# Another order for the four engines' lists, with TensorE's narrow steps next to each other

## What was changed

The order of the calls in the four loops (GpSimd, TensorE, ScalarE, VectorE) is another, and the table `WIDE` goes with it; no step is added, dropped or altered. The turn of the loop begins at another place, so the item numbers are smaller by one. Below, the TensorE list is whole; of the other lists only some steps are shown.

```diff
@@ -380,9 +380,9 @@
         clear(nc, S.values())
 
 
-WIDE = (("bc_c", "mix", 3), ("k", "project", 2), ("qc", "project", 1), ("gate", "finish", 2), ("q", "project", 2),
-        ("kT", "inverse", 2), ("vT", "project", 2), ("oT", "finish", 5), ("bc_a", "mix", 2), ("vhat", "project", 2),
-        ("v", "project", 1))
+WIDE = (("qc", "project", 0), ("bc_c", "mix", 2), ("gate", "finish", 1), ("k", "project", 1), ("oT", "finish", 4),
+        ("vT", "project", 1), ("kT", "inverse", 1), ("bc_a", "mix", 1), ("vhat", "project", 1), ("v", "project", 0),
+        ("q", "project", 0))
 XQ, XK, XV = range(3)
 OUT_PIECES = 7
 NAMES = "qkv"
@@ -794,22 +794,22 @@
...
-            for j in range(slots + 5):
...
+            for j in range(slots + 4):
...
+                start_inverse(j)
+                place_inverse(j - 1)
...
+                place_turned(j - 1)
...
                 query_key(j - 1)
...
-                place_inverse(j - 1)
...
-                place_turned(j - 1)
...
-                start_inverse(j)
...
@@ -1125,69 +1125,69 @@
-            for j in range(slots + 5):
-                project(j - 2, XV, (3,))
-                spread(j - 3, "bc_c", 0, coef, bc_c)
-                write_state(j - 3, 3)
-                correct6(j - 3)
-                out_products(j - 3, 4)
-                products(j - 3, 6)
-                level_x(j - 2, 1)
-                project(j - 2, XK, (0,))
-                project_q_carry(j - 1)
-                gate_rows(j - 2)
-                out_products(j - 3, 5)
-                read_state(j - 2, 0)
-                correct(j - 2, 1)
-                project(j - 2, XK, (1,))
-                project(j - 2, XQ, (0,))
-                solve(j - 2, 0)
-                out_products(j - 3, 6)
-                products(j - 2, 0)
-                level_x(j - 2, 2)
-                project(j - 2, XK, (2,))
-                project(j - 2, XK, (3,))
-                write_state(j - 2, 0)
-                correct(j - 2, 2)
-                products(j - 2, 1)
-                project(j - 2, XQ, (1,))
-                turn_features(j - 2)
-                read_state(j - 2, 1)
-                level_x(j - 2, 3)
-                project(j - 2, XQ, (2,))
-                project(j - 2, XQ, (3,))
-                turn_k(j - 2)
-                solve(j - 2, 1)
-                correct(j - 2, 3)
-                hidden(j - 2)
-                products(j - 2, 2)
-                turn_v(j - 2)
-                write_state(j - 2, 1)
-                turn_o(j - 5)
-                second_layer(j - 2)
-                level_x(j - 2, 4)
-                products(j - 2, 3)
-                spread(j - 2, "bc_a", 1, amp, bc_a)
-                out_products(j - 2, 0)
-                read_state(j - 2, 2)
-                correct(j - 2, 4)
-                products(j - 2, 4)
-                predict(j - 2)
-                solve(j - 2, 2)
-                out_products(j - 2, 1)
-                level_x5(j - 2)
+            for j in range(slots + 4):
+                solve(j - 2, 3)
+                project(j - 1, XQ, (3,))
+                project_q_carry(j)
+                spread(j - 2, "bc_c", 0, coef, bc_c)
+                out_products(j - 2, 5)
+                write_state(j - 2, 3)
+                level_x(j - 1, 1)
+                products(j - 2, 6)
-                write_state(j - 2, 2)
-                correct5(j - 2)
-                project(j - 1, XV, (0,))
-                out_products(j - 2, 2)
-                read_state(j - 2, 3)
-                project(j - 1, XV, (1,))
-                products(j - 2, 5)
-                solve(j - 2, 3)
-                project(j - 1, XV, (2,))
-                out_products(j - 2, 3)
-                level_x6(j - 2)
+                correct(j - 1, 1)
+                out_products(j - 2, 6)
+                read_state(j - 1, 0)
+                gate_rows(j - 1)
+                project(j - 1, XK, (0,))
+                project(j - 1, XK, (1,))
+                project(j - 1, XK, (2,))
+                solve(j - 1, 0)
+                project(j - 1, XK, (3,))
+                level_x(j - 1, 2)
+                products(j - 1, 0)
+                correct(j - 1, 2)
+                turn_o(j - 4)
+                write_state(j - 1, 0)
+                turn_features(j - 1)
+                turn_v(j - 1)
+                read_state(j - 1, 1)
+                products(j - 1, 1)
+                level_x(j - 1, 3)
+                hidden(j - 1)
+                correct(j - 1, 3)
+                turn_k(j - 1)
+                solve(j - 1, 1)
+                second_layer(j - 1)
+                level_x(j - 1, 4)
+                products(j - 1, 2)
+                correct(j - 1, 4)
+                out_products(j - 1, 0)
+                spread(j - 1, "bc_a", 1, amp, bc_a)
+                write_state(j - 1, 1)
+                predict(j - 1)
+                level_x5(j - 1)
+                products(j - 1, 3)
+                out_products(j - 1, 1)
+                correct5(j - 1)
+                read_state(j - 1, 2)
+                project(j, XV, (0,))
+                project(j, XV, (1,))
+                solve(j - 1, 2)
+                out_products(j - 1, 2)
+                products(j - 1, 4)
+                level_x6(j - 1)
+                project(j, XV, (2,))
+                write_state(j - 1, 2)
+                project(j, XV, (3,))
+                out_products(j - 1, 3)
+                read_state(j - 1, 3)
+                products(j - 1, 5)
+                correct6(j - 1)
+                project(j, XQ, (0,))
+                project(j, XQ, (1,))
+                out_products(j - 1, 4)
+                project(j, XQ, (2,))
@@ -1477,50 +1477,50 @@
...
-            for j in range(slots + 5):
...
-                take_w(j - 3, 3)
...
-                take_x6(j - 3)
-                take_raw(j - 2, XV)
...
-                take_x(j - 2, 1)
...
-                take_w(j - 2, 0)
...
-                take_x(j - 2, 2)
-                silu_of(j - 2, XV)
-                take_raw(j - 2, XK)
...
-                take_x(j - 2, 3)
...
-                take_raw(j - 2, XQ)
-                take_w(j - 2, 1)
...
-                silu_of(j - 2, XK)
...
+            for j in range(slots + 4):
...
-                take_x(j - 2, 4)
-                silu_of(j - 2, XQ)
...
                 take_w(j - 2, 2)
-                take_x5(j - 2)
...
+                take_x6(j - 2)
...
+                take_raw(j - 1, XV)
...
+                take_w(j - 2, 3)
...
+                take_raw(j - 1, XQ)
+                take_x(j - 1, 1)
...
+                silu_of(j - 1, XV)
+                take_x(j - 1, 2)
+                take_w(j - 1, 0)
...
+                take_raw(j - 1, XK)
...
+                silu_of(j - 1, XQ)
...
+                take_x(j - 1, 3)
...
+                take_w(j - 1, 1)
+                take_x(j - 1, 4)
...
+                silu_of(j - 1, XK)
...
+                take_x5(j - 1)
...
@@ -1826,65 +1826,65 @@
...
-            for j in range(slots + 5):
-                pick(j - 3, 4)
-                right_side(j - 3, 3)
...
-                scale_up(j - 3, 5)
-                invert(j - 2, 0)
-                turn_inverse(j - 2, 0)
...
-                new_state(j - 3, 3)
...
-                conv_tap(j - 2, XV, 0)
...
-                scale_up(j - 3, 6)
...
-                right_side(j - 2, 0)
-                invert(j - 2, 1)
-                conv_tap(j - 2, XV, 1)
-                turn_inverse(j - 2, 1)
-                conv_tap(j - 2, XV, 2)
-                pick(j - 2, 0)
-                scale_up(j - 2, 0)
...
-                new_state(j - 2, 0)
-                invert(j - 2, 2)
-                turn_inverse(j - 2, 2)
-                scale_up(j - 2, 1)
...
-                right_side(j - 2, 1)
-                conv_tap(j - 2, XK, 0)
-                pick(j - 2, 1)
-                conv_tap(j - 2, XK, 1)
-                conv_tap(j - 2, XK, 2)
-                invert(j - 2, 3)
-                conv_tap(j - 2, XQ, 0)
-                turn_inverse(j - 2, 3)
-                conv_tap(j - 2, XQ, 1)
-                scale_up(j - 2, 2)
-                new_state(j - 2, 1)
-                conv_tap(j - 2, XQ, 2)
...
-                pick(j - 2, 2)
-                scale_up(j - 2, 3)
...
-                invert(j - 2, 4)
+            for j in range(slots + 4):
                 pick(j - 2, 3)
-                right_side(j - 2, 2)
-                turn_inverse(j - 2, 4)
-                scale_up(j - 2, 4)
...
-                new_state(j - 2, 2)
...
+                pick(j - 2, 4)
+                invert(j - 1, 0)
+                right_side(j - 2, 3)
+                turn_inverse(j - 1, 0)
+                scale_up(j - 2, 5)
...
+                conv_tap(j - 1, XV, 0)
...
+                conv_tap(j - 1, XV, 1)
+                new_state(j - 2, 3)
+                conv_tap(j - 1, XV, 2)
...
+                conv_tap(j - 1, XQ, 0)
+                right_side(j - 1, 0)
...
```

(181 more changed lines are left out.)

19 lines of the change are left out of this document (removed).

## The program it belongs to

```python
q, k, v = (silu(short_conv(x @ W.T)) for W in (Wq, Wk, Wv))   # per head, 4 taps
beta, amp = two small MLPs of the error of k @ Wsv.T against v
g = -exp(A_log) * softplus(normalized(k) * amp + dt_bias)      # decay per key channel
def step(S, inp):
    q_t, k_t, v_t, g_t, b_t = inp
    S = S * exp(g_t)[..., None]
    kv = einsum('bhk,bhkv->bhv', k_t, S)
    delta = (v_t - kv) * b_t[..., None]
    S = S + k_t[..., None] * delta[..., None, :]
    return S, einsum('bhk,bhkv->bhv', q_t * scale, S)
out = (rmsnorm(o) * norm_w * sigmoid(gate)) @ Wo.T
```

## Where the time went without the edit

| | before |
|---|---|
| time, median of 3 runs | 1983.98 us (1981.7 to 1986.51) |
| the profiled execution | 1989.02 us |
| its span on the slowest core, the page's own | 1987.3 us |
| spans of the 8 cores | 1957.4 to 1987.3 us |
| TensorE (PE) busy | 1893.9 us, 95%, 40520 matmuls |
| VectorE (DVE) busy | 1580.8 us, 80% |
| ScalarE (ACT) busy | 1513.5 us, 76%, with 195 table loads of 250.2 us |
| GpSimd (POOL) busy | 592.7 us, 30% |
| DMA | 33.86 MB, mean 17 GB/s |
| granted clock, mean of core 0 | 0.961 |

### Profiler output for the unedited kernel

The page is one execution under the profiler, slowest core; times in us unless marked ns, Lnnn a source line. Parts: engine busy times, 40 slices in busy tenths (PEclk is TensorE's granted clock), DMA queues, the critical chain, the costliest instruction groups (busy, mean ns, idle before and its releaser), DMA issues. The chain is left out here.

```text
span 1987.3 us, 99671 instructions; the slowest of 8 cores (1957.4 to 1987.3 us)
## 1 busy us (share of the span) xinstructions
PE 1893.9 (95%) x40520; PEld 1315.8 (66%) x40520; DVE 1580.8 (80%) x4919; ACT 1513.5 (76%) x4874; POOL 592.7 (30%) x1177
## 2 busy tenths in 40 slices
PE   6978999999999999999999999999999999999997
PEld 3445776777776766767776767677676767676653
DVE  7837888789887979888897979887888889796523
ACT  3357888888878878888888888888888888787312
POOL 4203322333232333233332323332223333233201
PEclk9978999999989999999999999989999999998799
DMA  5000000000000000000000000000000000002001
GB/s 163 1 16 19 4 21 3 3 21 4 21 3 20 3 21 4 21 4 4 21 4 20 4 21 3 21 3 21 3 21 4 4 22 4 3 4 89 4 2 48
DMA packets 15981, 33.86 MB, mean 17 GB/s; under 512 B 2716, under 2 KB 5544, under 8 KB 15144
## 3 DMA queue, kind: packets, MB, share of 16 engines
q1 hardware_dynamic: 15240, 26.17, 4.1%
q10 hardware_dynamic: 288, 1.31, 0.2%
HBM read 25.11 MB, written 2.36 MB: 14 GB/s over the span
## 5 line engine op out<-in xcount | busy, mean ns | idle before, releaser
L833 PE MATMUL h_ps_wide<-yT,wqkv 128*128 128x512 f32 x1152 | 623.9, 640 | 4.5 <-ACT h_v L1226 2.3
L725 POOL COPY full<-h_N 32x128 f32<-32x128 f32 x256 | 104.3, 407 | 705.5 <-DVE h_N L1738 696.8
L1721 DVE TENSOR_TENSOR h_keys<-h_keys,h_decay_up 128x512 f32<-128x512 f32 x384 | 266.0, 693 | 13.1 <-PE h_ps_high L958 6.0
L1199 ACT ACT_TABLE_LOAD x195 | 250.2, 1283 | 3.4
L833 PEld LDWEIGHTS h_ps_wide<-yT,wqkv 128*128 128x128 f32 x1152 | 186.8, 194 | 74.5 <-issue 59.1
L1254 ACT ACTIVATE h_unread<-h_sq_e 128x128 f32<-128x128 f32 x512 | 152.0, 301 | 1.9
L1430 ACT COPY h_w<-h_ps_chain 128x128 f32<-128x128 f32 x256 | 67.1, 262 | 112.9 <-PE h_ps_chain L1071 110.5
L1760 DVE SCALAR_TENSOR_TENSOR h_rhs<-h_vT,h_beta,h_ps_chain 128x128 f32<-128x128 f32 x240 | 82.4, 343 | 87.2 <-PE h_ps_o L1061 55.4
L1547 DVE SCALAR_TENSOR_TENSOR h_v<-raw,conv_tab,h_v 128x512 f32<-128x512 f32 x192 | 141.9, 739 | 9.7 <-ACT h_v L1226 9.5
L1547 DVE SCALAR_TENSOR_TENSOR h_keys<-raw,conv_tab,h_keys 128x512 f32<-128x512 f32 x192 | 143.2, 746 | 5.9 <-ACT h_keys L1226 3.5
L958 PE MATMUL h_ps_low<-h_keys 128*32 128x16 f32 (+1 forms) x6656 | 141.6, 195 | 4.4 <-issue 3.1
(11 more groups left out here) (234 smaller groups left out, 4742.3 us busy)
## 6 DMA issues: line engine op xcount, KB each, us to landing
wqkv<-in_wq SPq DMA_DIRECT2D x16, 256.0 KB, 2.6
wqkv<-in_wk SPq DMA_DIRECT2D x16, 256.0 KB, 3.1
wqkv<-in_wv SPq DMA_DIRECT2D x16, 256.0 KB, 3.9
yT<-in_wo SPq DMA_DIRECT2D x1, 4096.0 KB, 13.5
f_x<-in_x SPq DMA_DIRECT2D x2, 1024.0 KB, 11.0
f_w<-in_ffn_w SPq DMA_DIRECT2D x4, 256.0 KB, 4.4
f_x<-in_x SPq DMA_DIRECT2D x4, 256.0 KB, 7.2
x<-in_x SPq DMA_DIRECT2D x1, 1024.0 KB, 14.5
```

What stands on the lines that cost most here:

```text
L725: a = pool.tensor_copy(full("inverse", j)[strip, :, strip], by_chunk(block_inverse(j), 32)[strip, :, :])
L833: mm = pe.matmul(out[:, :], M["wqkv"][:, n % 2, x, t * P:(t + 1) * P], M["yT"][:, t, i * TT:(i + 1) * TT], start=(t == 0), stop=(t == sh.k ...
L1199: nc.scalar.preload_act_table_set(name)
L1721: dve.tensor_tensor(both, both, by, ALU.mult).then_inc(Sm["scaled"], 1)
```

## Measured

The kernel now needs 4.0% more time.

The changed kernel takes 2062.98 us (median of 4 runs, 2049.84 to 2079.32) where the kernel before takes 1982.97 us (4 runs). The ratio is 1.0405, with a 95% interval from 1.0315 to 1.0494: 80 us slower, where 1942 us had been predicted.

A forecast was written before the change was run, and what follows sets the result against it. The prediction took TensorE, 95% busy, to bound the loop. It summed 1984 - 64 (fewer changes of width) + 22 (late copies) = 1942 us, 8 times in 10 between 1910 and 1986 us.

The forecast's parts named there:

- TensorE bounds the loop: Whole loop: TensorE is 95% busy, and in two turns read one group follows the other with hardly a gap.
- A run of narrow steps costs 0.2 us beyond its own work, 13 runs become 8: TensorE's list: each narrow run between wide steps costs about 0.2 us extra; 13 a turn become 8, saving 1.0 us.
- 64 us gained by five fewer changes of width and back, 22 us lost to waits: TensorE over 64 turns: five fewer narrow runs save 64 us; late ScalarE copies cost 0.35 us a turn, 22 us.
- `correct` waits for ScalarE's copy, 22 us: `correct`, now following `level_x` in its group: some ScalarE copies come late, costing 0.35 us a turn, 22 us.
- The way to the slower side: All five groups: copies and VectorE's inverse turns late, 96 us, ending at 2016 us; slower by over 0.2%: chance 0.18.

## Review

### Why the prediction was wrong

**The main cause.** The change makes the kernel 80 us (4.05%) slower since TensorE's granted clock falls more often. In the profiled executions the mean over the cores goes from 0.973 to 0.926, which takes 98 us more of the mean span, while everything else together became 22 us shorter (76 us more in all). Of the 98 us, 86 are time at half clock, and 12 come from one die that spent some 130 us a core at 0.81. In the two shortest executions of the changed kernel the clock takes 81 to 84 us more than before and the rest is 16 us shorter. The new order leaves stretches in each turn in which TensorE does little but narrow steps; the clock drops from its upper level (2.4 GHz) to the lower one (1.2 GHz) for microseconds, and the wide steps in and just behind such stretches take up to twice their time: `read_state`, `predict` and `spread` together took 43 us more, while the projections, all told, took 29 us less. Shown by what was added: one surplus 128-column matmul ahead of each of three wide steps in those stretches made the changed kernel 29 us faster (2034 us, clock 0.960), the same matmuls beside the projections made it 27 us slower (2090 us, clock 0.930), and narrow work of about the same length in the thin places took the clock to 0.916 (ratio 1.0735 to the kernel before, against 1.0244 with the wide work).

**"TensorE bounds the loop": right**, and it is why the clock counts in full. The busy share alone did not tell the two kernels apart: 95% before, 94% after.

**"A run of narrow steps costs 0.2 us beyond its own work, 13 runs become 8": right.** The traces count 13.0 and 8.0 runs a turn, and a wide pair is still followed after 0.23 us by a wide step and 0.32 us by a narrow one. The Trainium skill, page TensorEngine Tiling, section Key Properties, has it that changing the tiling mode "drains the TensorE"; the 0.10 us each way fit that.

**"64 us gained by five fewer changes of width and back, 22 us lost to waits": of the right sign, and about right in size for what was tested.** With the `correct` steps of the levels 1 to 5 put back behind the next wide step, which brings back four of the five narrow runs, the kernel took 48 us more (2111 us). Of these, 29 to 35 us are in span times clock, the measure of the schedule alone; four runs at 0.2 us in 64 turns are 51 us, less the 22 us of waits 29 us. The waits were there (TensorE stood still for 56.9 us in 1600 us, and for 41.1 us with the `correct` steps put back), though mostly of another kind than the sum had. The whole new order gains 16 to 22 us in that measure, where the sum had 42, so the rest of it loses 13 us or more.

**"`correct` waits for ScalarE's copy, 22 us": too large, and not where the danger lay.** On the core looked at TensorE waited for that copy for 1.5 us in 1600 us. Its pauses, all kinds together, grew from 28.9 to 56.9 us, but most carry no semaphore, fall into runs of narrow steps and have no cause that the profile shows.

**The step that failed:** the durations of the kernel before, all read at full clock, were summed as if the clock would stay as it was. The page had shown the clock with digits below 9, the mean of the slowest core was 0.961, and no term of the sum stood for it. The term that was put at nothing measured 81 to 98 us. The way to the slower side was looked for in waits (2016 us), and neither it nor the range up to 1986 us had room for the clock. Here the saving at the narrow steps, 16 to 22 us, was lost several times over at the clock: the question "what is in each stretch now, by full-width work" was not asked. The Trainium skill, page TensorE: Matmul & The Clock Gate, section "What's actually happening", says that a clock gate follows how busy TensorE has been recently. Here the trace showed the clock at 0.50 right behind 6 us in which the busy time of TensorE was 100%, so busy time as the profile counts it is not enough to tell.

**What stays open.** Grouping the `correct` steps behind their `level_x` did not lower the clock: with them put back it was 0.926 as well. So it is the placing of the other steps. Between `correct` 2 and `predict` the old list has one `read_state` more, and in the turns that have them three of the core's own q slices, which the new list puts behind those of v. Which of these moves did it was not isolated. Moving `turn_v` alone into the thinnest place gave 2049 and 2054 us at a clock of 0.940, where the changed kernel's two shortest executions took 2050 and 2054 us at 0.934; `read_state` then waited for the state (56.8 us of weight loads held up, 28.7 before that move).

The amount of pauses does not account for the fall. Two kernels with nearly the same pauses (49.0 and 47.6 us on core 0, the wide surplus in the thin stretches and beside the projections) stood at half clock for 164 and 292 us a core, and the kernel with the `correct` steps put back had fewer pauses than the changed one (41.1 against 56.9 us) and 312 us at half clock against 279. A pause was still seen ahead of some falls, and what share of the half-clock time such falls have was not measured. And with the wide surplus in both kernels the new order is still 1.7% slower, at a clock of 0.960 against 0.975.

### What to carry to other kernels

When a reorder thins out what TensorE does in a stretch, read the granted clock beside the busy share, and price the stretch behind it at the lower clock too: span times mean clock, of both kernels, separates the schedule from the clock at once. Where a stretch is thin, moving or even adding full-width work there can pay for itself, and a control with the same work elsewhere shows whether it is the place that counts. Grouping narrow steps was worth about 0.1 us at each change of width spared in this kernel; a new order has to keep wide work between the groups.

### What the runs showed of the hardware that was not expected

- The clock falls to 0.50 behind a stretch without any idle time (busy 3.00 of 3.00 us twice in a row, then PEclk 0.50), and work made of 32x32 matmuls of 16 columns does not hold it up: adding it lowered the mean clock from 0.926 (0.934 in the two shortest executions) to 0.916.
- Added work made a kernel faster: 192 matmuls more, 29 us less.
- A third level was seen. In the profiled execution of the changed kernel the four cores of die 1 spent 133, 132, 133 and 110 us at 0.81. A row of it, core 4:

```profile
1000.00:1001.00 1.00, 1.00 (x28) 0.82 (x30) 0.87 (x3) 0.91 (x3) 0.00 (x0) 0.81 1.04 399
```

The Trainium skill, page TensorE: Matmul & The Clock Gate, section Seeing it yourself, tells of a limiter that takes a whole die to 13/16 of the clock (0.8125) when three of its cores run dense matmuls. The level agrees with this trace, and here all four cores of the die have it. In the trace of the kernel before with the wide surplus only cores 6 and 7 have it, for 142 us each, and cores 4 and 5 of the same die never, so the level did not always hold for a whole die. The trigger was not tested.
- The pauses without a releaser inside runs of narrow steps are longer where the steps are grouped: at `correct` of the levels 1 to 4 they were 22.4 us in 1600 us of core 0, 25 of them and up to 2.3 us each, where the kernel before had 1.5 us. With the `correct` steps taken out of their groups they were 5.4 us. What ends them the profile does not show.
